# Transposing the attention queries in the rounded fp32r format

### What does this kernel compute?

```python
x = x + attention(layernorm(x), ctx_512, ctx_512)     # x: 8 x 128 x 256, ctx: 8 x 128 x 64
    scores = einsum('bkgsd,bktd->bkgst', qh, kh) / sqrt(8)
    weights = softmax(scores, axis=-1)
    out = einsum('bkgst,bktd->bkgsd', weights, vh)
x = x + ffn(layernorm(x))                             # 2 shared blocks and 32 experts, 6 chosen per token
```

### What does the change do?

The tile `qsplit` is declared fp32r, and so everything that is written to it is rounded to that format. Before, the rounded parts were written so through a view, while the residues were written as full fp32. A rounded copy of the identity, `ident_r`, is made once by ScalarE, and TensorE waits for it before the first transposes. The transposes of `queries` and `shifted_queries` read both operands as fp32r and write PSUM through an fp32r view. The other transposes (attention output, tokens, gates, sums) keep fp32.

```diff
-        qsplit = [sb(f"qsplit{n}", [P, HEADS, TERMS, HD]) for n in range(2)]
+        qsplit = [sb(f"qsplit{n}", [P, HEADS, TERMS, HD], F32R) for n in range(2)]
+        ident_r = sb("ident_r", [P, P], F32R)
...
# queries, TensorE (shifted_queries: the same with bank 6)
-                    last = pe.transpose(ps[:, 4, j * P:(j + 1) * P], cols[:, at:at + P], ident)
+                    last = pe.transpose(ps[:, 4, j * P:(j + 1) * P].bitcast(F32R), cols[:, at:at + P], ident_r[:, :])
...
             pe.wait_ge(consts_loaded, 16)
+            pe.wait_ge(ident_ready, 1)
             pe.wait_ge(cleared, 2)
...
# ScalarE, after the first two key parts
+            eng.activation(ident_r[:, :], ident, ACT.Copy).then_inc(ident_ready, 1)
...
# residue of the queries, VectorE (GpSimd: the same for batch 1)
-                dve.tensor_tensor(qsplit[p][:, :, 1, :], normed(b), qsplit[p][:, :, 0, :], ALU.subtract) \
+                dve.tensor_tensor(qsplit[p][:, :, 1, :], normed(b), qsplit[p][:, :, 0, :].bitcast(F32), ALU.subtract) \
...
# shift, GpSimd
-                pool.tensor_copy(qsplit[p][:, heads, 3, 0].bitcast(F32R), shift_row[:, heads]).then_inc(shift_hi_ready, 1)
+                pool.tensor_copy(qsplit[p][:, heads, 3, 0], shift_row[:, heads]).then_inc(shift_hi_ready, 1)
                 pool.wait_ge(shift_hi_ready, KVH * b + half + 1)
-                pool.tensor_tensor(qsplit[p][:, heads, 3, 1], shift_row[:, heads], qsplit[p][:, heads, 3, 0], ALU.subtract) \
+                pool.tensor_tensor(qsplit[p][:, heads, 3, 1], shift_row[:, heads], qsplit[p][:, heads, 3, 0].bitcast(F32), ALU.subtract) \
```

More of the change, by code:

```diff
@@ L162, in xattn_moe_kernel @@
         pool_step = sem("pool_step")
-        cleared = sem("cleared")
+        cleared, ident_ready = sem("cleared"), sem("ident_ready")
         k_hi_ready, k_less_ready, k_terms_ready, k_pad_ready = (
@@ L348, in shifted_queries @@
                     at = (GROUP * half + g) * P
-                    last = pe.transpose(ps[:, 6, g * P:(g + 1) * P], cols[:, at:at + P], ident)
+                    last = pe.transpose(ps[:, 6, g * P:(g + 1) * P].bitcast(F32R), cols[:, at:at + P], ident_r[:, :])
                 last.then_inc(t2_done, 1)
@@ L673, in _ @@
             eng.wait_ge(cleared, 1)
-            eng.activation(warm[:, :], qsplit[0][:, 0, 3, 0:1], ACT.Exp)
+            eng.activation(warm[:, :], qsplit[0][:, 0, 3, 0:1].bitcast(F32), ACT.Exp)
             for n in range(EARLY):
                 k_hi_of(n)
+            eng.activation(ident_r[:, :], ident, ACT.Copy).then_inc(ident_ready, 1)
             eng.wait_ge(q_norm_ready, 2)
@@ L679, in _ @@
             for term in (0, 2):
-                eng.activation(qsplit[1][:, :, term, :].bitcast(F32R), xn[:, 1, :].rearrange("p (h d) -> p h d", d=HD),
+                eng.activation(qsplit[1][:, :, term, :], xn[:, 1, :].rearrange("p (h d) -> p h d", d=HD),
                                ACT.Copy).then_inc(q_second_hi_ready, 1)
@@ L806, in split_hi @@
                 dve.wait_ge(q_norm_ready, b + 1)
-                dve.tensor_copy(qsplit[p][:, :, 0, :].bitcast(F32R), normed(b)).then_inc(vec, 1)
+                dve.tensor_copy(qsplit[p][:, :, 0, :], normed(b)).then_inc(vec, 1)
                 steps[0] += 1
             def split_dup(b, p):
-                dve.tensor_copy(qsplit[p][:, :, 2, :].bitcast(F32R), normed(b))
+                dve.tensor_copy(qsplit[p][:, :, 2, :], normed(b))
             def split_lo(b, p):
                 dve.wait_ge(vec, steps[0])
-                dve.tensor_tensor(qsplit[p][:, :, 1, :], normed(b), qsplit[p][:, :, 0, :], ALU.subtract) \
+                dve.tensor_tensor(qsplit[p][:, :, 1, :], normed(b), qsplit[p][:, :, 0, :].bitcast(F32), ALU.subtract) \
                    .then_inc(q_first_ready, 1)
@@ L895, in next_queries @@
                     dve.wait_ge(t2_done, KVH)
-                    dve.memset(qsplit[0][:, :, 3, 0:2], 0.0)
+                    dve.memset(qsplit[0][:, :, 3, 0:2].bitcast(F32), 0.0)
                     split_hi(2, 0)
@@ L1073, in _ @@
             for n in range(2):
-                pool.memset(qsplit[n][:, :, 3, :], 0.0).then_inc(cleared, 1)
+                pool.memset(qsplit[n][:, :, 3, :].bitcast(F32), 0.0).then_inc(cleared, 1)
             def queries(b, p, groups=len(LATER)):
@@ L1081, in queries @@
                 pool.tensor_copy(qsplit[p][:, :, 2, :], q_hi[:, b - DIRECT, :].bitcast(F32).rearrange("p (h d) -> p h d", d=HD))
-                pool.memset(qsplit[p][:, :, 3, 0:2], 0.0)
+                pool.memset(qsplit[p][:, :, 3, 0:2].bitcast(F32), 0.0)
                 pool.tensor_copy(qsplit[p][:, :, 1, :], q_lo[:, b - DIRECT, :].rearrange("p (h d) -> p h d", d=HD)) \
@@ L1174, in _ @@
                     pool.tensor_tensor(qsplit[1][:, :, 1, :], xn[:, 1, :].rearrange("p (h d) -> p h d", d=HD),
-                                       qsplit[1][:, :, 0, :], ALU.subtract).then_inc(q_first_ready, 1)
+                                       qsplit[1][:, :, 0, :].bitcast(F32), ALU.subtract).then_inc(q_first_ready, 1)
             power_and_newton(0, slice(EARLY, B), 2, 0, ln1_ready)
```

### What did one profiled run look like?

The page is one execution under the profiler, slowest core; times in us unless marked ns, Lnnn a source line. Parts: engine busy times, 40 slices in busy tenths (PEclk is TensorE's granted clock), DMA queues, the critical chain, the costliest instruction groups (busy, mean ns, idle before and its releaser), DMA issues.

```text
span 305.9 us, 4314 instructions
## 1 busy us (share of the span) xinstructions
PE 276.9 (91%) x1296; PEld 205.9 (67%) x1296; DVE 177.8 (58%) x298; ACT 192.3 (63%) x304; POOL 104.6 (34%) x170
## 2 busy tenths in 40 slices
PE   0479889999997895999999999999999999999894
PEld 0246546666445673778888888888888888888674
DVE  2957767777845879148455355464553544634554
ACT  4187778888883453468665765666657656666431
POOL 2673363222455154027323332233223322330220
PEclk9999999999999799899999999999999999999999
DMA  6700000000001101266544344353352444562103
GB/s 205 291 4 22 11 20 16 17 15 6 2 6 57 42 2 34 53 204 217 180 131 176 104 166 140 118 186 110 123 183 105 154 155 118 171 245 103 33 1 137
DMA packets 18572, 31.09 MB, mean 102 GB/s; under 512 B 2912, under 2 KB 13280, under 8 KB 18432
## 3 DMA queue, kind: packets, MB, share of 16 engines
q1 hardware_dynamic: 18416, 30.68, 30.8%
q10 hardware_dynamic: 144, 0.26, 0.2%
HBM read 28.96 MB, written 1.18 MB: 99 GB/s over the span
## 4 chain that ended last, share of the span: by engine, by line
PE 78%; DVE 10%; ACT 4%; DMA 3%; issue 2%; POOL 1%; DVEq 0%; SPq 0%; ACTq 0%; POOLq 0%
PE ps L486 28%; PE ps L456 26%; PE ps L339 6%; PE ps L371 5%; PE ps L358 5%; PE ps L325 3%; PE ps L349 2%; DMA gate_bc<-gate_scratch 2%; DMA x_all<-x_in 1%; PE ps L380 1%; DVE act_lo L1042 1%; DVE act L1038 1%; DVE gsum L989 1%; ACT k_parts L670 1%; DVE shift L842 1%
## 5 line engine op out<-in xcount | busy, mean ns | idle before, releaser
L1042 DVE TENSOR_TENSOR act_lo<-act,act_hi 128x1024 fp32r<-128x1024 f32 x33 | 40.6, 1231 | 71.3 <-ACT act_hi L661 71.3
L486 PE MATMUL ps<-act_hi,w_hi 128*128 128x512 f32 x136 | 53.6, 394 | 1.9 <-DVE act_lo L1042 1.7
L842 DVE TENSOR_REDUCE shift<-ps 128x4 f32<-128x512 f32 x64 | 43.4, 688 | 18.9 <-PE ps L339 17.9
L486 PE MATMUL ps<-act_lo,w_hi 128*128 128x512 f32 x136 | 53.3, 392 | 0.0
L1038 DVE TENSOR_TENSOR act<-probs,gate_bc 128x1024 f32<-128x1024 f32 x30 | 45.2, 1506 | 13.9 <-DMA gate_bc<-gate_scratch 10.5
L486 PE MATMUL ps<-act_hi,w_lo 128*128 128x512 f32 x136 | 52.9, 389 | 0.0
L1136 POOL TENSOR_TENSOR w_lo<-w_raw,w_hi 128x256 fp32r<-128x256 f32 x32 | 29.9, 936 | 64.3 <-ACT w_hi L631 64.3
L456 PE MATMUL ps<-xT_hi,w_hi 128*128 128x512 f32 x128 | 51.2, 400 | 0.0
L456 PE MATMUL ps<-xT_lo,w_hi 128*128 128x512 f32 x128 | 50.9, 398 | 0.0
L456 PE MATMUL ps<-xT_hi,w_lo 128*128 128x512 f32 x128 | 50.8, 397 | 0.0
L1141 POOL TENSOR_TENSOR w_lo<-w_raw,w_hi 128x256 fp32r<-128x256 f32 x34 | 26.7, 784 | 61.9 <-ACT w_hi L636 61.9
(11 more groups left out here) (124 smaller groups left out, 343.2 us busy)
## 6 DMA issues: line engine op xcount, KB each, us to landing
gate_bc<-gate_scratch SPq DMA_DIRECT2D x30, 512.0 KB, 4.0
w_raw<-w_in SPq DMA_DIRECT2D x68, 128.0 KB, 2.0
v_all<-v_in SPq DMA_DIRECT2D x1, 1024.0 KB, 10.4
krep<-gate_scratch SPq DMA_DIRECT2D x2, 512.0 KB, 4.7
out<-x_all SPq DMA_DIRECT2D x4, 256.0 KB, 2.3
x_all<-x_in SPq DMA_DIRECT2D x1, 768.0 KB, 6.7
krep<-krep_in SPq DMA_DIRECT2D x1, 768.0 KB, 8.1
k_pad<-k_hi SPq DMA_DIRECT2D x48, 16.0 KB, 1.8
```

The lines of the kernel that those rows point to most:

```text
L486: last = pe.matmul(ps[:, 2 * c + h, :], w[p][:, c, :], a[p][:, toks], start=first and k == 0, stop=final and k == 2)
L842: dve.tensor_reduce(shift[:, n, :], ps[:, n % 2, :].rearrange("p (k t) -> p k t", k=KV4), AX_X, ALU.max, negate=True).then_inc(s_reduced, 1)
L1042: dve.tensor_tensor(act_lo[j % 2][:, :], act[j % 2][:, :], act_hi[j % 2][:, :].bitcast(F32), ALU.subtract) \
```

### What were the times without the change?

| | |
|---|---|
| median of 3 runs | 308.36 us (307.94 to 308.82) |
| the profiled execution | 308.44 us, span 305.9 us |
| TensorE matmul busy | 276.9 us (91% of the span) |
| TensorE weight load busy | 205.9 us (67%) |
| ScalarE, VectorE, GpSimd busy | 192.3, 177.8, 104.6 us |
| mean granted TensorE clock | 0.989 |
| chain of waits, TensorE's share | 78% |
| of it L325 (`queries`) and L349 (`shifted_queries`) | 3% and 2% |

### What happened to the run time?

Run time went down by 0.54%.

The changed kernel takes 306.14 us as the median of 12 runs (304.26 to 307.23), against 308.13 us for the kernel before in the same comparison. The ratio is 0.9946, with a 95% interval from 0.9919 to 0.9972: faster by 0.5%, or about 1.7 us (0.9 to 2.5); the two medians alone lie 2.0 us apart. The profiled execution took 304.93 us, with a span of 303.1 us.

A forecast was written before the change was run, and what follows sets the result against it. TensorE was taken to set the pace of attention. Transposes at about 83 ns instead of 110 gain 3.5 us, less 0.5 us of waiting for GpSimd, leaving 3.0 us: 305.4 us, range 301.8 to 309.2.

The forecast's parts named there:

- TensorE bounds attention, and the groups are on the path: Attention stage, 32 to 84 us: TensorE busy 50.22 of 52 us, and nearly all 32 transposing groups on the chain of waits.
- The pitch of a transpose: Queries and shifted-queries transposes in attention: from 110 to about 83 ns per 128 columns, 3.5 us gained over 128 transposes.
- The worry that fp32r weights would hold it at 110 ns: Transposes in attention: if fp32r weight loads keep 0.11 us between starts, the pitch stays and nothing is gained.
- What the matmul behind a group does: Score matmul behind each transposing group in attention: the prediction gave it no term, so no cost was summed.
- The part that GpSimd takes back: Second shift group of a batch: TensorE arrives earlier and waits longer for GpSimd's weights, 0.5 us off the gain.
- The identity copy and the rounded residues: ScalarE's identity copy before the first queries costs nothing; writing rounded residues costs about what it did.
- The way to the other side: Attention transposes: load and matmul don't overlap, 168 ns each, 7.4 us more, kernel 315.8 us; slower was given 0.16.

The follow-up runs named there:

- run 85: Not a run label: "run" is a verb here; in series, fp32r transposes follow each other every 85 ns and plain fp32r matmuls every 110 ns.

### Why was the prediction right, and where it was wrong?

The kernel became 0.5% faster, 306.14 us against 308.13 us, where 305.4 us was forecast with a range of 301.8 to 309.2. Direction and range held. The forecast gain was 3.0 us, and about 1.7 us came; that it wasn't further off is partly luck, for two errors in the sum went opposite ways, as is shown below. The main cause is that four transposes on TensorE, which sets the pace of attention, take 0.30 us in fp32r instead of 0.44 us, and that half of this is given back by the score matmul behind them, which takes 0.30 us instead of 0.23. With the transposes alone put back to fp32, and everything else of the change kept, the kernel took 308.06 us, 1.0002 times the time before (0.9974 to 1.003).

**TensorE bounds attention, and the groups are on the path.** Right. TensorE's matmuls are busy 50.34 of the 52 us between 32 and 84 us after the change, 50.22 us before. The steady batch fell from 8.29 to 8.10 us, with every step of the chain a TensorE instruction.

**The pitch of a transpose,** from one to the next. Right in the main, with luck in it: the prediction put it half way between 58 and 110 ns, at about 83 ns, for no other reason than that this is the middle. In the kernel it was 75 ns as the mean of a group of four, and 85 ns in a series of 32 where nothing was waited for. Within a group the first two transposes end 0.06 and 0.07 us after what is ahead of them, and the last two take what they take in the long series. The worry that fp32r weights would hold it at 110 ns was fair for a plain matmul, for which a series of 128-column fp32r matmuls gave 110 ns with loads of 192 ns. It doesn't hold for a transpose, whose load kept its 141 ns. At 75 ns, 128 transposes are 4.5 us less by estimate, where 3.5 us was taken.

**What the matmul behind a group does.** This is the step that failed, for the prediction's sum had no term for it. It considered the long fp32r weight load only as a bound on the transposes themselves. The load of the score matmul behind them starts while the last transposes run: at 55.37 us, with the matmul at 55.41 us. Behind an fp32 group this load is hidden, and behind an fp32r group 0.07 us shows. In a series away from all other engines, four fp32 transposes and two wide matmuls took 0.90 us and four fp32r transposes and the same two 0.83 us, so 0.07 us stays of the 0.14 us. There the load of 0.19 us ended 0.08 us ahead of the last fp32 transpose, but together with the last fp32r transpose, and the wide matmul ended 0.31 us after its load in both. In a kernel with both kinds of groups, the score matmul took 0.30 us behind fp32r and 0.23 us behind fp32. A product with the values, whose weights are only 32 columns, took 0.99 us behind an fp32r group as elsewhere. At four groups a batch the score matmuls take back 0.28 us of 0.56 us, which the sum had at nothing; over 32 groups that is an estimated 2.2 us. The Trainium skill, in "TensorE: Matmul & The Clock Gate", section "Architectural detail: the array is 16× 32×32, not 1× 128×128", says that the queue "can pull LDWEIGHTS ahead of in-flight MATMULs". The traces agree: the first load of a transposing group starts at 54.87 us, while a wide matmul runs, and its matmul at 55.11 us.

**The part that GpSimd takes back.** Right. The second of the two transposing groups that carry the maxima of a batch waits for GpSimd to put them in, and the prediction took 0.5 us off for it. The group takes 0.39 us where the free ones take 0.30, 0.09 us in each batch, which over the six or so steady batches is 0.5 us. Issued one score pair later, it took 0.29 us and the kernel 305.74 us; the batch fell only from 8.10 to 8.06 us, as a score matmul then waited for the maxima on VectorE (0.34 us instead of 0.23).

**The identity copy and the rounded residues.** Not refuted, and shown only within limits. With them kept and the transposes put back, a batch took 8.29 us, as in the kernel before, and the time was the same within 0.9 us. But in that profile attention was 0.64 us longer than before. One wait of TensorE for ScalarE's copy of the queries lasted 1.11 us, as in every profile with the change, against 0.79 us before. Whether the added parts cause this is open.

**The way to the other side** was a transpose of 168 ns, with the load and the matmul one after the other, and 315.8 us. No series showed it; the slowest fp32r operation of 128 columns took 110 ns.

**The sum, done again.** The first product with the values starts 0.74 us earlier, and from there to the last one another 1.02 us is saved (61.29 us before, 60.27 after), 1.76 us in all. With the queries groups alone in fp32r attention was 0.70 us shorter and the time 0.9969 of before, about 1.0 us. With the second shifted group moved too, it was 2.3 us shorter and the time 0.9922, about 2.4 us. These times follow the length of attention, though their intervals overlap. With the transposes put back they don't: attention was 0.64 us longer than before and the time 1.0002. As the prediction sums it, the terms are by estimate 4.5 us for the transposes, less 2.2 us given back, less 0.5 us of waiting, which makes 1.8 us. The gain of the transposes was taken 1.0 us too small, and this hid a part of the term that was missing.

### What carries over to other kernels?

On an engine that overlaps weight loads with matmuls, price a shorter instruction together with the one behind it: a load that was hidden under 110 ns may show under 75 ns, and here that took half of the gain. Measure the pair, not the instruction, with a short series of the real mix (0.90 against 0.83 us a unit) where no other engine takes part. When a stage gets faster, look at once for the deliveries that were just in time; moving one consumer by one place took away 0.16 us a batch, and 0.11 us of it came back as a wait for the next engine. Here a product with a short weight load was the better neighbour behind such a group, since it gave nothing back.

### What did the runs show of the hardware that was not expected?

A transpose and a plain matmul load the same 128 fp32r columns at different lengths, 141 and 192 ns, and run 85 and 110 ns apart in series. So the format of the data alone doesn't tell the cost of a load.

In the first 25 us TensorE ran its wide matmuls at 0.43 us, against 0.23 us later, while the granted clock read 1.00. There a group took 0.47 us in fp32r and 0.85 us in fp32, and the score matmul behind it 0.55 and 0.43 us. That leaves 0.26 us a group, against 0.07 us later, so the change is worth more per group on a slow TensorE. The changed kernel kept the slow pace for about 1 us longer, and still had pairs 0.43 us apart at 26.40 us, where the kernel before had 0.23 us from 26.30 us on. It isn't the format: on the chain of waits the last wide matmul of 0.43 us starts at 25.05 us before and at 26.60 us after, but at 26.80 us with the transposes back in fp32, and at 24.86 us with the one group moved. Why is open.

From the last product with the values to the end of the span it took 214.8 us before and 213.8 us after, but 214.7, 215.5 and 213.2 us in the three variants that were profiled (transposes back, queries alone, group moved), though that code is the same in all. The granted clock falls there at different places; for the kernel before the windows view shows this (columns: PE busy, clock, DMA share, GB/s),

```profile
102.00:106.00 4.00, 4.00 (x15) 0.69 0.01 4
...
121.00:126.00 5.00, 4.07 (x16) 0.66 0.12 26
```

and for the changed kernel this.

```profile
102.00:106.00 4.00, 4.00 (x21) 1.00 0.00 0
...
121.00:126.00 5.00, 5.00 (x20) 0.84 0.23 56
```

Two single profiles can thus differ by a microsecond more or less than the change is worth. Whether the earlier end of attention shifts these falls, or chance does, wasn't settled; the variant with the queries alone had a mean clock of 0.94 between 100 and 130 us, as the changed kernel, and yet the longest remainder.
